# Routing of tokens to experts: rows kept in token order and fetched through inverted places, in place of a scatter by expert

### Which function is being tuned?

```python
def _L1_ffn_ref(x, Wr, br, W1, b1, W2, b2):      # D = 256, E = 8, H = 1024, K = 2
    scores = jnp.einsum('bsd,de->bse', x, Wr) + br
    _, topk_idx = jax.lax.top_k(scores, K)
    indicator = jax.nn.one_hot(topk_idx, E, dtype=scores.dtype).sum(-2)
    weights = jax.nn.softmax(jnp.where(indicator > 0, scores, neg_inf), axis=-1)
    out = jnp.zeros_like(x)
    for i in range(E):
        xi = x * indicator[..., i:i + 1]
        h = jax.nn.relu(jnp.einsum('bsd,dh->bsh', xi, W1[i]) + b1[i])
        yi = jnp.einsum('bsh,hd->bsd', h, W2[i]) + b2[i]
        out = out + yi * weights[..., i:i + 1]
    return out
...
x = x + _L1_ffn_ref(_layernorm(x, axis=-1), ...)
```

### Which lines change?

- `xs` holds the rows once, in token order. Each chunk of 4 turns is written by one plain DMA of SyncE, with no place needed. The per-chunk ranks and scans are gone, and the payload has three buffers instead of four.
- After the last chunk, counts, ranks and places of all 32 turns are worked out in one pass on VectorE. The places (64 columns of 128) are then inverted: for four groups of 16 columns VectorE builds one-hot matrices of the lane (16 x 128) and of the slot (two of 16 x 71), ScalarE scales one of these, and TensorE adds up 16 products a group. What comes out, `slot`, names the row of `xs` for each lane of the 71 groups of 128 rows.
- In `experts` the rows of a tile are fetched by GpSimd with one indirect DMA per 128 rows, in the same program order as its adds: before the add of tile k-1 stands the fetch of tile k+3. SyncE's loads of rows are gone. `add` itself, and what VectorE waits for, are as before.

```diff
+            def to_slots(g):
+                pe.wait_ge(lane_r, g + 1)
+                pe.wait_ge(slot_r, g + 1)
+                for i in range(GR):
+                    last = nc.tensor.matmul(ps_i[:, 0:2 * SLOTS], in_lane[:, GR * g + i, :], in_slot[g % 3][:, i, :, :],
+                                            start=(g == 0 and i == 0), stop=(g == NG - 1 and i == GR - 1))
+                last.then_inc(slot_mm, 1)
...
@@ route, sync
-            for q in range(NS, 2 * E):
-                load_half(q)
...
+            sp.dma_start(xs[0:P, :], pad[:, :]).then_inc(padded, 16)
+            for c in range(NK):
+                sp.wait_ge(xn_r, TK * (c + 1))
+                sp.wait_ge(meta_r, c + 1)
+                sp.dma_start(xs[(TK * c + 1) * P:(TK * (c + 1) + 1) * P, :].rearrange("(i p) d -> p i d", p=P), pay[c % NB][:, :, :]
+                             ).then_inc(sent[c % NB], 16)
+                for q in range(NS + highs_to(c), min(NS + highs_to(c + 1), 2 * E)):
+                    load_half(q)
@@ route, gpsimd
-            for t in range(NT):
-                c, i = divmod(t, TK)
-                pool.wait_ge(meta_r, c + 1)
-                for k in range(2):
-                    g.indirect_dma_start(out=xs[:, :], out_offset=bass.IndirectOffsetOnAxis(ap=pos[c % NB][:, i, k:k + 1], axis=0),
-                                         in_=pay[c % NB][:, i, :], in_offset=None, bounds_check=last_row,
-                                         oob_is_err=True).then_inc(sent[t % (NB * TK)], 16)
@@ route, scalar
+            for g in range(NG):
+                act.wait_ge(spot_r, g + 1)
+                nc.scalar.activation(in_slot[g % 3][:, :, 1, :], in_slot[g % 3][:, :, 1, :], ACT.Copy,
+                                     scale=lane[:, 0:1]).then_inc(slot_r, 1)
@@ route, vector: place
-                dve.wait_ge(rank_mm, 2 * (c + 1))
-                link_on(v.tensor_copy(tot[:, :, :], ps_c[1][:, 0:TK * E].rearrange("p (t e) -> p t e", e=E)))
-                for e in range(E):
-                    last = v.tensor_tensor_scan(incl[:, :, e], ones[:, 0:TK], tot[:, :, e], run[:, e:e + 1],
-                                                ALU.mult, ALU.add)
...
@@ route, vector: after the last chunk
-                if m < NK - 1:
-                    lows(highs_to(m), highs_to(m + 1))
+                lows(highs_to(m), highs_to(m + 1))
+            then(v.tensor_copy(tot[:, :, :], ps_c[1][:, 0:NT * E].rearrange("p (t e) -> p t e", e=E)))
+            for e in range(E):
+                last = v.tensor_tensor_scan(incl[:, :, e], ones[:, 0:NT], tot[:, :, e], 0.0, ALU.mult, ALU.add)
...
+            def spread(g):
+                mine = slice(GR * g, GR * g + GR)
+                at = in_slot[g % 3]
+                v.tensor_tensor(in_lane[:, mine, :], line[:, :].unsqueeze(1).to_broadcast([P, GR, P]),
+                                part_f[:, 0, mine].unsqueeze(2).to_broadcast([P, GR, P]), ALU.is_equal).then_inc(lane_r, 1)
+                need(dve, slot_mm, g - 2)
+                then(v.tensor_tensor(at[:, :, 1, :], line[:, 0:SLOTS].unsqueeze(1).to_broadcast([P, GR, SLOTS]),
+                                     part_f[:, 1, mine].unsqueeze(2).to_broadcast([P, GR, SLOTS]), ALU.is_equal))
+                t0 = GR * g % NT
+                v.tensor_tensor(at[:, :, 0, :], at[:, :, 1, :],
+                                turn_no[:, t0:t0 + GR].unsqueeze(2).to_broadcast([P, GR, SLOTS]), ALU.mult).then_inc(spot_r, 1)
+            for g in range(NG):
+                spread(g)
...
+            dve.wait_ge(slot_mm, NG)
+            then(v.tensor_copy(lane_v[:, :], ps_i[:, SLOTS:2 * SLOTS]))
+            v.scalar_tensor_tensor(out=slot[:, :], in0=ps_i[:, 0:SLOTS], scalar=float(P), in1=lane_v[:, :],
+                                   op0=ALU.mult, op1=ALU.add)
@@ experts, sync
-                    sp.dma_start(row[j][:, q0:q1, :], xs[bass.ds(r * rows, rows), :].rearrange("(q p) d -> p q d", p=P)
-                                 ).then_inc(row_in[j], 16)
@@ experts, gpsimd
+            def fetch(i, j):
+                need(pool, t_r, i - 1)
+                need(pool, meta_r, i - 1)
+                for q in range(rows_of(i).stop):
+                    n = 2 * i + q
+                    nc.gpsimd.indirect_dma_start(out=row[j][:, q, :], out_offset=None, in_=xs[:, :],
+                                                 in_offset=bass.IndirectOffsetOnAxis(ap=slot[:, n:n + 1].bitcast(U32), axis=0),
+                                                 bounds_check=last_sent, oob_is_err=True).then_inc(row_in[j], 16)
...
-            in_pairs(nc.gpsimd, 0, 0, add)
+            for i in range(3):
+                fetch(i, i % 2)
+            for k in range(NTL + 1):
+                if there(k + 3, NTL):
+                    fetch(k + 3, (k + 3) % 2)
+                if there(k - 1, NTL):
+                    add(k - 1, (k - 1) % 2)
```

More of the change, by code:

```diff
@@ L50 @@
 TR = 2 * P
-CAP = T + TR
 ROW = D + 4
@@ L56 @@
 NTL = ND + NM
+SLOTS = 2 * ND + NH
 EPS = 1e-5
@@ L1683, in _, with route @@
                             low_rank(low_group(TC * k + i))
-def route(nc, w, router, b1T, eid, x_res, mv, rstd, nmr, ident, w2, ssq, sums, unscale, xs, acc, table):
+def route(nc, w, router, b1T, eid, x_res, mv, rstd, nmr, ident, w2, ssq, sums, unscale, xs, acc, table, slot):
     TK = 4
-    NB = 4
+    NB = 3
     NK = NT // TK
     NS = 4
+    GR = 16
+    NG = 2 * NT // GR
     HIGHS = ((),) + 5 * ((1, 3),) + 2 * ((0, 1, 3),)
@@ L1704, in route @@
         idf = s.sb("idf", [P, TK, 2])
-        oh = s.sb("oh", [P, 2, TK, E])
-        ind, tot, incl = s.sb("ind", [P, TK, E]), s.sb("tot", [P, TK, E]), s.sb("incl", [P, TK, E])
-        run = s.sb("run", [P, E])
+        oh = s.sb("oh", [P, 2, NT, E])
+        ind, tot = s.sb("ind", [P, NT, E]), s.sb("tot", [P, NT, E])
+        line, turn_no, lane = s.sb("line", [P, P]), s.sb("turn_no", [P, NT]), s.sb("lane", [P, 1])
+        spot, spot_i = s.sb("spot", [P, 2 * NT]), s.sb("spot_i", [P, 2 * NT], I32)
+        part_i, part_f = s.sb("part_i", [P, 2, 2 * NT], I32), s.sb("part_f", [P, 2, 2 * NT])
+        lane_v = s.sb("lane_v", [P, SLOTS])
+        begin, limit = s.sb("begin", [P, 2, E]), s.sb("limit", [P, E])
+        scratch = x_res[:, :, :].rearrange("p t d -> p (t d)").bitcast(F16)
+        in_lane = scratch[:, 0:2 * NT * P].rearrange("p (m k) -> p m k", m=2 * NT)
+        in_slot = [scratch[:, 2 * NT * P + j * GR * 2 * SLOTS:2 * NT * P + (j + 1) * GR * 2 * SLOTS]
+                   .rearrange("p (m c k) -> p m c k", m=GR, c=2) for j in range(3)]
+        rest = NT * D - 2 * NT * E
+        incl, after = (x_res[:, :, :].rearrange("p t d -> p (t d)")[:, rest + j * NT * E:rest + (j + 1) * NT * E]
+                       .rearrange("p (t e) -> p t e", e=E) for j in range(2))
         ones = s.sb("ones", [P, P])
@@ L1710, in route @@
         wt = s.sb("wt", [P, 3, TK])
-        posf = s.sb("posf", [P, TK, 2])
-        pos = [s.sb(f"pos{j}", [P, TK, 2], U32) for j in range(NB)]
         tok = s.sb("tok", [P, NT], U32)
-        base = s.sb("base", [P, E])
         stage = [s.sb(f"stage{j}", [P, WN // 2]) for j in range(NS)]
@@ L1720, in route @@
         pad = s.sb("pad", [P, ROW])
[L1721 removed]
+        ntf, nti = s.sb("ntf", [P, 2, E]), s.sb("nti", [P, 2, E], I32)
         cum, want, give, left = (s.sb(n, [P, 2, E]) for n in ("cum", "want", "give", "left"))
[L1723 removed]
+        whole, lone, spare = s.sb("whole", [P, E]), s.sb("lone", [P, E]), s.sb("spare", [P, 1])
         tid = s.sb("tid", [P, ND + NH])
         ge = s.sb("ge", [P, ND + NH, E])
[L1726 removed]
+        tf = s.sb("tf", [P, ND + NH])
         cnt = s.sb("cnt", [P, E], I32)
@@ L1730, in route @@
         ps_c = [s.ps(f"ps_c{j}", [P, CH]) for j in range(2)]
-        (cst, xn_r, t_r, xt_r, sc_mm, sc_r, c, e_r, d_r, b1_t, b1_c, ind_r, rank_mm, cnt_r, padded,
+        ps_i = s.ps("ps_i", [P, CH])
+        (cst, xn_r, t_r, xt_r, sc_mm, sc_r, c, e_r, d_r, b1_t, b1_c, ind_r, rank_mm, padded,
          meta_r) = (s.sem(n) for n in (
             "cst", "xn_r", "t_r", "xt_r", "sc_mm", "sc_r", "c", "e_r", "d_r", "b1_t", "b1_c", "ind_r",
-            "rank_mm", "cnt_r", "padded", "meta_r"))
-        sent = [s.sem(f"sent{j}") for j in range(NB * TK)]
+            "rank_mm", "padded", "meta_r"))
+        sent = [s.sem(f"sent{j}") for j in range(NB)]
+        lane_r, spot_r, slot_r, slot_mm = (s.sem(n) for n in ("lane_r", "spot_r", "slot_r", "slot_mm"))
         half_in = [s.sem(f"half_in{j}") for j in range(NS)]
@@ L1762, in _ @@
             router["copy"](sp, E - 1)
-            for q in range(NS, 2 * E):
-                load_half(q)
             sp.wait_ge(cst, CONSTS)
-            for q in range(TR // P):
-                sp.dma_start(xs[E * CAP + q * P:E * CAP + (q + 1) * P, :], pad[:, :]).then_inc(padded, 16)
-            sp.wait_ge(cnt_r, 1)
-            for e in range(E):
[L1770 to L1773, removed]
```

(156 more changed lines are left out.)

1 line of the change is left out of this document (added).

### What does the profiler show before the change?

How to read it: one execution, slowest core, us unless ns; L and a number is a source line. 1 busy time by engine, 2 the same in 40 slices (tenths; PEclk the granted TensorE clock), 3 DMA queues, 4 the chain that set the end, 5 groups by cost and what they waited for, 6 DMA issues and landing times. The chain is left out here.

```text
span 1416.7 us, 28369 instructions
## 1 busy us (share of the span) xinstructions
PE 1213.7 (86%) x8633; PEld 922.5 (65%) x8634; DVE 1024.1 (72%) x2058; ACT 802.4 (57%) x1212; POOL 522.8 (37%) x423
## 2 busy tenths in 40 slices
PE   8779999958988575997999997740899999999995
PEld 4437777753433464784676776730789999999874
DVE  5868899887989595685888887864466656665633
ACT  3646565565599597555888886730434433443341
POOL 2057777700000000002888874675123232323222
PEclk9989999999999557999999999555899999999998
DMA  6010000000034774001222423455222323232210
GB/s 228 4 67 2 0 0 0 1 1 1 0 144 184 257 240 171 1 1 49 83 94 87 125 89 99 164 190 170 72 49 45 56 45 48 42 54 45 48 29 7
DMA packets 61448, 106.06 MB, mean 75 GB/s; under 512 B 7489, under 2 KB 48705, under 8 KB 60737
## 3 DMA queue, kind: packets, MB, share of 16 engines
q1 hardware_dynamic: 48080, 88.24, 19.5%
q0 software_dynamic: 13296, 16.92, 6.4%
HBM read 66.96 MB, written 39.10 MB: 75 GB/s over the span
## 5 line engine op out<-in xcount | busy, mean ns | idle before, releaser
L2308 POOL DMA_INDIRECT out<-ex_yo,ex_mt x71 | 114.7, 1615 | 315.4 <-DVE ex_yo L2283 168.3
L2217 ACT ACTIVATE ex_hT<-ex_ps_h,e_b1T,e_unscale 128x256 f32<-128x256 f32 (+1 forms) x312 | 144.2, 546 | 113.4 <-PE ex_ps_h L2174 113.4
L2174 PE MATMUL ex_ps_h<-ex_xT_hi,a_arena 128*128 128x256 f16 (+1 forms) x1248 | 203.2, 265 | 0.9 <-issue 0.8
L607 PE MATMUL at_ps_y<-c_VW,at_pT_hi 128*128 (+1 forms) x1024 | 171.1, 273 | 3.5 <-DVE main_x_res L740 3.5
L927 POOL TENSOR_TENSOR at_sc<-at_sc,at_ri 128x960 f32<-128x960 f32 (+1 forms) x96 | 145.4, 1528 | 68.7 <-DVE at_ri L735 68.1
L2174 PE MATMUL ex_ps_h<-ex_xT_lo,a_arena 128*128 128x256 f16 (+1 forms) x624 | 164.3, 264 | 0.0
L585 PE MATMUL at_ps_s<-a_arena,at_xnT_hi 128*128 (+1 forms) x512 | 158.5, 392 | 4.3 <-issue 4.3
L2187 PE MATMUL ex_ps_y<-a_arena,ex_hT_hi 128*128 x568 | 154.9, 273 | 4.8 <-DVE ex_hT_lo L2265 4.0
L2187 PE MATMUL ex_ps_y<-e_w_lo,ex_hT_hi 128*128 x568 | 154.9, 273 | 0.0
L2187 PE MATMUL ex_ps_y<-a_arena,ex_hT_lo 128*128 x568 | 154.8, 273 | 0.0
L927 POOL TENSOR_TENSOR at_sc<-at_sc,at_mx 128x960 f32<-128x960 f32 (+1 forms) x96 | 134.3, 1413 | 25.9 <-DVE at_mx L712 25.8
(11 more groups left out here) (350 smaller groups left out, 2784.1 us busy)
## 6 DMA issues: line engine op xcount, KB each, us to landing
at_half<-in_L_ffn_W SPq DMA_DIRECT2D x32, 512.0 KB, 4.3
up_scratch<-gm_stg SPq DMA_DIRECT2D x16, 768.0 KB, 3.2
gm_stg<-up_scratch SPq DMA_DIRECT2D x16, 768.0 KB, 4.3
ex_row<-xs SPq DMA_DIRECT2D x32, 260.0 KB, 3.0
rt_stage<-in_L_ffn_W SPq DMA_DIRECT2D x16, 512.0 KB, 5.2
main_x_res<-in_x SPq DMA_DIRECT2D x8, 512.0 KB, 12.6
out<-main_x_res SPq DMA_DIRECT2D x8, 512.0 KB, 6.4
xs<-rt_pad SPq DMA_DIRECT2D x18, 130.0 KB, 2.3
```

The costliest lines, as they stand in the source:

```text
L607: last = nc.tensor.matmul(ps_y[:, 0:D], a[j][:, n, :], b[:, bass.ds(off + n * D, D)], start=(n == 0 and i == 0), stop=(n == NP - 1 and i = ...
L2174: last = nc.tensor.matmul(ps_h[:, n, at], a[:, bass.ds(e * WN + d * HID + n * P, P)], b[:, d, at], start=(m == 0), stop=(m == 3 * DT - 1))
L2217: last = nc.scalar.activation(hT[:, n, at], ps_h[:, n, at], ACT.Relu, bias=b1T[:, bass.ds(e * HT + n, 1)], scale=unscale[:, 0, bass.ds(e, 1)])
L2308: nc.gpsimd.indirect_dma_start(out=acc[:, :], out_offset=bass.IndirectOffsetOnAxis(ap=mt[j][:, q, 1:2].bitcast(U32), axis=0), in_=yo[j][:, ...
```

### How fast was the old version?

| | us |
|---|---|
| median of 3 runs | 1415.35 (1413.43 to 1419.0) |
| the profiled execution | 1418.53 |
| its span in the trace | 1416.7 |

### What was expected?

The prediction took a loop of landing, VectorE, two fetches and two adds, 14.3 us a tile, to bound the experts. It summed 1415 + 108 (experts) + 4 (routing) to about 1528 us, range 1495 to 1565.

### Faster or slower?

Slower: a run takes 7.1% more time than it did.

| | before | after |
|---|---|---|
| median, us | 1418.07 (10 runs) | 1518.66 (9 runs) |
| span of the profiled execution | 1416.7 | 1517.1 |
| first transpose of the experts, from the span's start | 993.26 | 986.62 |
| from there to the end of the span | 423.4 | 530.5 |

The changed kernel takes 1.0713 times as long (95% interval 1.0694 to 1.0732). Some executions of a kernel fall in a slower state, over 1.5% above its fastest, and are left out of every time and ratio here. Routing ends 6.6 us earlier and the experts take 107.1 us longer. Of the 6.6 us, 3.15 were there when routing began: its first operation on VectorE starts at 876.57 us in this profile and at 879.72 in that of the kernel before, and the code ahead of it is the same in both kernels. Counted from that operation, routing takes 110.05 us instead of 113.54, so it is 3.5 us shorter.

What follows compares the result with a forecast made beforehand.

Steps and rivals of the forecast that it cites:

- the ring: Experts, GpSimd and VectorE: add landing, metadata copy, two fetches and next add form a loop of 14.3 us a tile.
- The sum for the experts: Experts: 3.4 us over 10.9 a tile, for 31 tiles about 105 us, plus 3 while the loop fills.
- two fetches, until the next add is issued: Experts, GpSimd: two fetches at the price of an indirect issue, 0.97 + 0.30 us each.
- two adds, until VectorE saw the second landed: Experts, GpSimd: two chained adds, each about 1.6 us of issue and 3.9 to 4.0 until landed, together 11.07 us.
- VectorE's writes and copy, until the fetch begins: Experts, VectorE: 0.7 us between the landing of an add and the fetches.
- a fall of the clock under stalls: Experts, TensorE: its clock could fall with the stalls and add more time; no size given.
- the step that missed: Routing: the first transpose of the experts stands about 4 us later than 993.26.
- the size of the gain in the chunks: Routing, VectorE: each chunk loses some 3 us of scans and small operations; the last chunk ends about 15 us sooner.
- The part behind the last chunk: Routing: 3.7 us of `low`, about 10 of counts and places, 20 of one-hots, then last scale, products and two fetches.
- The way to the other side: Experts: adds land sooner, fetches fit under TensorE's 10.9 us, routing ends 8 us earlier: 1407 us; faster given 4%.

### Why the forecast of a much slower kernel came true

**The main cause.** The changed kernel is 100.6 us slower (1518.66 against 1418.07) because each tile's row fetch waits for an add to land, and the next add waits for the fetch. The rows of a tile are fetched by GpSimd, which issues the fetch of tile k+3 ahead of the add of tile k-1. The fetch waits for VectorE's metadata copy of tile k+1. VectorE comes to that copy only after it has written tile k's token numbers, and this write waits until the add of tile k-2 has landed. One turn of the ring took 14.42 us in the trace, where TensorE needs 10.9 for a tile. With nothing changed but the order of these two steps on VectorE, the kernel took 1413.29 us, 105 us less, and a tile 11.02 us. The forecast had named this ring, link by link, and 14.3 us for it. The mechanism was right; that the size came out to 0.1 us was luck, as the next table shows.

**The sum for the experts.** 108 us more were forecast and 107.1 measured (530.5 against 423.4). But the parts of the turn were all off, by +1.7, -2.4 and +0.8 us, and made up for each other:

| part of a turn | forecast | trace |
|---|---|---|
| two fetches, until the next add is issued | 2.5 | 4.21 |
| two adds, until VectorE saw the second landed | 11.07 | 8.72 |
| VectorE's writes and copy, until the fetch begins | 0.7 | 1.49 |
| sum | 14.3 | 14.42 |

- The fetches had been priced by the scatter of the routing, 0.97 + 0.30 us. In the ring the first took 2.06 us and the second 1.53. Each began while VectorE was at a tensor_tensor of the splits of the activations, with 1.10 and 0.61 us of it left, and ended some 0.9 us after that operation (the last section has the rows). With VectorE's copy put ahead of the write of the token numbers, the first fetch began ahead of the splits and took 1.09; the second began with 0.47 us of a cast left and took 1.39. With a third fetch for each tile, that one was issued when VectorE had finished its splits, and took 1.01.
- The two adds had been priced with waits of 3.93 and 3.98 us, both taken for landings. Only the first is one: the row of the kernel before says that what ended the 3.98 us was VectorE's result (`DVE ex_yo`), in a stage that TensorE paced. So the 11.07 us were the tile time that TensorE set, and no measure of how long two adds take. In the ring the first wait was 2.97 us, and from the end of the second issue (1197.60) until VectorE went on (1200.17) it was 2.57 us. Why the first wait is shorter by 1 us is open: its median from 1020 to 1380 was 3.96 us in the kernel before, 3.05 in the changed kernel, 3.04 with the copy put first, and 3.34 where SyncE loaded the rows.
- The forecast counted VectorE's own 0.67 us and left out the way to GpSimd. From the end of the copy (1200.84) to the start of the fetch (1201.66) 0.82 us pass.

**TensorE's clock.** The forecast named a fall of the clock under stalls as what could add more. From 1020 to 1380 the granted clock was 0.95 on average instead of 1.00 (2.4 GHz throughout) with TensorE busy 83% of the time: it stood at the lower level, 1.2 GHz, for a small part. In one tile TensorE had waited 2.75 us for rows before 1207.42; from 1207.4 to 1212.0 the granted clock was 0.67, from 1212.0 to 1218.8 it was 0.97. It cost nothing that shows: in all 31 tiles of the ring VectorE's wait before the write of the token numbers was ended by the landing of an add, and not by TensorE.

**Routing: the step that missed.** It was forecast to end 4 us later and ended 6.6 us earlier, 3.5 us earlier when counted from its own first operation. The step that failed is the size of the gain in the chunks: the last chunk was to come 15 us sooner with the ranks and scans gone, and its metadata was ready at 943.93 us instead of 967.69, 23.8 us sooner. The first and the last chunk's metadata, of the kernel before:

```profile
889.66 0.16 DVE L1990 COPY rt_pay<-rt_tok 128x4 uint32<-128x4 uint32 x1
...
967.52 0.17 DVE L1990 COPY rt_pay<-rt_tok 128x4 uint32<-128x4 uint32 x1
```

and of the changed kernel:

```profile
886.71 0.16 DVE L2006 COPY rt_pay<-rt_tok 128x4 uint32<-128x4 uint32 x1
...
943.76 0.17 DVE L2006 COPY rt_pay<-rt_tok 128x4 uint32<-128x4 uint32 x1
```

About 3 us were there at the first chunk already. The seven chunks behind it took 57.05 us instead of 77.86: 20.8 us less, or 3.0 us for each, which is the whole of the rank work that each of them lost (3.0 us on VectorE in the last chunk of the kernel before, 967.89 to 970.89). The part behind the last chunk was nearly right: from its metadata to the first transpose 42.7 us instead of 25.6, so 17 us more, where the forecast comes to 19. In that part VectorE built the one-hots in 19.4 us (957.27 to 976.69), and 20 had been said.

Why the 3 us came through whole, though VectorE isn't always busy in these chunks, is in part argued. The loading of W2 hangs on the same chunks: a load waits until `low` on VectorE has freed its stage, and `low` stood behind the rank work. The lines on the stages of W2, of the kernel before:

```profile
its engine sat idle before it (us, times) until:
  DMA rt_stage<-in_L_ffn_W: 30.4, 8
...
DMA to landing us min/median/max: 4.2/5.2/7.2
```

and of the changed kernel:

```profile
its engine sat idle before it (us, times) until:
  DMA rt_stage<-in_L_ffn_W: 16.0, 5
...
DMA to landing us min/median/max: 4.3/4.7/7.3
```

ScalarE waited 30.4 us in all for these loads before and 16.0 us after. The loads started earlier, and they landed in 4.7 us instead of 5.2, with the rows written once instead of twice. How much each of the two gave wasn't separated. With the changed routing and rows loaded by SyncE the kernel took 0.997 times the time before (0.9957 to 0.9984), so there is a gain; but there the first transpose comes 107.4 us after the start of routing and in the changed kernel 110.05, so that gain isn't the routing's alone.

The forecast's total was added up as about 1528 us; its terms, 1415 + 108 + 4, give 1527.

**The way to the other side.** The forecast named one: the adds land so much sooner that the fetches fit under 10.9 us. The two adds did take 2.4 us less than forecast, but the fetches and the handoff took 2.5 us more. That two fetches a tile can be hidden is true: in the order that puts the copy first, the first of them goes out before VectorE has seen the add land, and the kernel is no slower than before.

### What carries over to other kernels?

When work moves to another engine's queue, follow what each instruction there waits for back through the in-order engines on the way, and look whether the path comes back to that queue; busy shares (47% for GpSimd here) don't show such a ring. Its period is the sum of issues, landings and handoffs, about 0.8 us for one from VectorE to GpSimd here. Put the step that releases a fetch ahead of any step that waits for a landing: here one exchange of two small steps was worth 105 us. And before a wait is taken from a row as a landing, read what ended it: where another engine sets the pace, the wait can be that engine's.

### What did the runs show of the hardware?

The issue of an indirect DMA on GpSimd took 1.01 us with VectorE quiet and up to 2.30 us with VectorE at its splits. By the traces, what counts is the operation that VectorE is at when the issue begins. Timelines of the kernel with a third fetch, first VectorE, then GpSimd:

```profile
1033.82 1.23 DVE L2277 TENSOR_TENSOR ex_hT_lo<-ex_hT,ex_hT_hi 128x1024 f16<-128x1024 f32 x1
1034.96 0.69 DVE L2275 CAST ex_hT_hi<-ex_hT 128x1024 f16<-128x1024 f32 x1
1035.68 1.23 DVE L2277 TENSOR_TENSOR ex_hT_lo<-ex_hT,ex_hT_hi 128x1024 f16<-128x1024 f32 x1
```

```profile
1033.98 2.04 POOL L2322 DMA_INDIRECT ex_row<-xs,e_slot  x1 [3.71 <-DVE ex_meta L2247]
1036.33 1.50 POOL L2322 DMA_INDIRECT ex_row<-xs,e_slot  x1 [0.30 <-issue]
```

The first fetch begins with 1.07 us of a tensor_tensor left and ends 0.97 us after it. The second has no cast in it at all: it begins with 0.58 us of a tensor_tensor left and ends 0.92 us after it. A tile of the same kernel where the fetch begins 0.18 us ahead of the tensor_tensor, with 0.14 us of a cast left, again VectorE and then GpSimd:

```profile
1365.84 1.23 DVE L2277 TENSOR_TENSOR ex_hT_lo<-ex_hT,ex_hT_hi 128x1024 f16<-128x1024 f32 x1
1367.70 0.92 DVE L2275 CAST ex_hT_hi<-ex_hT 128x1024 f16<-128x1024 f32 x1 [0.64 <-ACT ex_hT L2229]
```

```profile
1365.66 1.11 POOL L2322 DMA_INDIRECT ex_row<-xs,e_slot  x1 [3.97 <-DVE ex_meta L2247]
1367.08 1.05 POOL L2322 DMA_INDIRECT ex_row<-xs,e_slot  x1 [0.30 <-issue]
```

The tensor_tensor that begins within the first of these left it at 1.11 us, and the cast that begins within the second left it at 1.05. A cast that is under way when the issue begins holds it like a tensor_tensor (0.47 us left, 1.39 us of issue). In the three kernels with fetches on GpSimd, from 1000 us on, 146 fetches begin with 0.1 us or more left of a cast or tensor_tensor of the splits; 141 of them end 0.88 to 0.98 us after it, four end 1.15 to 1.21 us after it, and one that began 0.03 us after the start of its tensor_tensor wasn't held. The 70 that begin beside neither took 1.01 to 1.33 us. This is read from the traces; no run changed it alone.

The Trainium skill, page "SBUF — State Buffer", section "Who interferes with whom", says that casts and copies of VectorE can take the port pair that it shares with GpSimd whole, and that a DMA issued on GpSimd then waits with its descriptors. These rows agree for the casts. The same section of the Trainium skill tells of a probe in which a tensor_copy seemed to stall a DMA and a tensor_tensor did not; here a tensor_tensor under way goes with an issue of 2.04 us instead of 1.01, and the measurement decides.
